# Four stages reordered and rebuffered in a four-layer graph network kernel

### What is the reference?

```python
edge_index = jnp.stack([src, dst])            # 106250 edges, 6250 nodes of 256 numbers
h = jnp.maximum(_layernorm(x, axis=-1), 0.0)
x = x + _L0_gnn_ref(h, edge_index, edge_attr_4, edge_attr_16, ...)
h = jnp.maximum(_layernorm(x, axis=-1), 0.0)
x = x + _L1_gnn_ref(h, src, dst, L1_gnn_W_src, L1_gnn_gamma, L1_gnn_beta)
h = jnp.maximum(_layernorm(x, axis=-1), 0.0)
x = x + _L2_gnn_ref(h, edge_index, edge_attr_64, L2_gnn_W, ...)
h = jnp.maximum(_layernorm(x, axis=-1), 0.0)
x = x + _L3_gnn_ref(h, edge_index, L3_gnn_W, ...)
...
# layer 0: messages from the sender's row, a radial net of the edge and four harmonics
m0e = tpw[:, 0] * x0 * sh0[:, None] + tpw[:, 3] * jnp.einsum('ecx,ex->ec', x1, sh1) * inv3
m1e = tpw[:, 1][:, :, None] * x0[:, :, None] * sh1[:, None, :] + tpw[:, 2][:, :, None] * x1 * sh0[:, None, None]
msg0 = jax.ops.segment_sum(m0e, rcv, num_segments=n)
...
# layer 1: mean of the senders' rows, batch norm
msgs = feat_src[src]
sums = jax.ops.segment_sum(msgs, dst, num_segments=n)
rst = sums / jnp.maximum(deg, 1.0)[:, None, None]
...
# layers 2 and 3: attention over incoming edges, then (layer 2 shown; layer 3 has no residual here)
h = out.reshape(n, HEADS * C) + bias
y = x + h
mu = jnp.mean(y, axis=-1, keepdims=True)
var = jnp.var(y, axis=-1, keepdims=True)
return (y - mu) * jax.lax.rsqrt(var + LN_EPS) * gamma + beta
```

### What was edited?

In `prepare`, VectorE mends the last gathered edges after 21 of the projection's 49 tiles instead of after 42, and the two blocks of bookkeeping come after 21 and 35 tiles instead of 7 and 21. In `convolve`, ScalarE's spread of the gathered rows is put half a batch earlier, ahead of the radial stages. In `aggregate`, batches have 8 steps, not 10; there are six banks of sums, not four, and four one-hot buffers, not two; the edge scores take one bank each; ScalarE copies the turned edge features first, then makes the one-hots two batches ahead, then copies the scores; and all engines' loops have bodies of 12 batches instead of 2 or 4. In `attend`, TensorE adds message, residual and bias in PSUM by multiplications with the identity and a row of ones, ScalarE and VectorE read the sum from there, VectorE makes the products one group ahead, and GpSimd has no work left.

```diff
 NB = ST // U
-U2 = 10
+U2 = 8
 NB2 = ST // U2
 UC = 8
 NBC = ST // UC
-SECOND, THIRD = 7, 21
-EU = 10
+SECOND, THIRD = 21, 35
+EU = 8
...
             c.inc(nc.vector.tensor_copy(k.dst_in[:, 0:4 * P], ps[2][:, 0:4 * P]))
             c.inc(nc.vector.tensor_copy(k.dst_in[:, 4 * P:Z * P], ps[3][:, 0:3 * P]))
             project(0, SECOND)
+            v.wait_ge(S[f"g{(Z - 1) % 3}"], 32 * ((Z - 1) // 3 + 1))
+            v.wait_ge(S["tl"], 32)
+            for t_, to, n in zip(tail, (extra, extrs), (LE * 16, LE * 4)):
+                last = to[(Z - 1) % 3][:, 0:n]
+                step(nc.vector.tensor_scalar(t_[:, :], t_[:, :], tailed[:, 0:1], None, ALU.mult))
+                nc.vector.scalar_tensor_tensor(out=last, in0=last, scalar=tailed[:, 1:2], in1=t_[:, :], op0=ALU.mult,
+                                               op1=ALU.add).then_inc(S["fx"], 1)
             v.wait_ge(S["ml"], 16)
             c.inc(nc.vector.tensor_copy(k.node_tile[:, :], row[:, :]))
...
             c.inc(nc.vector.memset(nt[:, NB - 1:NB, U], 0))
             c.inc(nc.vector.tensor_copy(nt[:, 0:NB - 1, U], ps[2][0:1, 1:NB]))
             step(nc.vector.tensor_copy(k.mask[:, :], ps[2][:, 64:64 + NB]))
-            project(THIRD, NT - G)
-            v.wait_ge(S[f"g{(Z - 1) % 3}"], 32 * ((Z - 1) // 3 + 1))
-            v.wait_ge(S["tl"], 32)
-            for t_, to, n in zip(tail, (extra, extrs), (LE * 16, LE * 4)):
-                last = to[(Z - 1) % 3][:, 0:n]
-                step(nc.vector.tensor_scalar(t_[:, :], t_[:, :], tailed[:, 0:1], None, ALU.mult))
-                nc.vector.scalar_tensor_tensor(out=last, in0=last, scalar=tailed[:, 1:2], in1=t_[:, :], op0=ALU.mult,
-                                               op1=ALU.add).then_inc(S["fx"], 1)
-            project(NT - G, NT)
+            project(THIRD, NT)
 
 
...
         W = D + 1
+        RING = 6
+        NF = (ET + EU - 1) // EU
         idx = [sb(f"idx{b}", [P, U2], I32) for b in range(4)]
         rows = [sb(f"rows{b}", [P, U2, W]) for b in range(4)]
-        sel = [sb(f"sel{b}", [P, U2, P]) for b in range(2)]
-        psA = es.enter_context(nc.psum_tensor(tag + "psA", [P, 4, 512], F32))
+        sel = [sb(f"sel{b}", [P, U2, P]) for b in range(4)]
...
+        psA = pt("psA", [P, RING, 512])
+        psF = pt("psF", [P, 512])
+        psS = pt("psS", [2 * H, 512])
...
-        def eras(eng, body):
-
-            for b in range(4):
-                body(b, b, 0, EU)
-            with eng.Fori(1, FT // EU // 4) as i:
-                for b in range(4):
-                    body(i * 4 + b, b, i, EU)
-            for t in range(FT // EU // 4 * 4, NB2):
-                body(t, t % 4, t // 4, EU if t < FT // EU else 1 if t == FT // EU else 0)
-
         i_sem, r_sem = [S[f"idx{b}"] for b in range(4)], [S[f"gat{b}"] for b in range(4)]
...
+        AGE = 12
+
+        def eras(eng, body):
+
+            for t in range(AGE):
+                body(t, t, 0, True)
+            with eng.Fori(1, NF // AGE) as i:
+                for c in range(AGE):
+                    body(i * AGE + c, c, i, True)
+            for t in range(NF // AGE * AGE, NB2):
+                body(t, t % AGE, t // AGE, t < NF)
+
+        def turns(c, i):
+
+            return i * (AGE // 4) + c // 4
...
-                g.wait_ge(i_sem[b], i * 16 + 16)
-                if later(i):
+            def gather(t, c, i, left):
+                b, n = c % 4, turns(c, i)
+                g.wait_ge(i_sem[b], n * 16 + 16)
+                if later(n):
                     g.wait_ge(S["mm"], (t - 3) * U2)
...
-            def multiply(t, b, i, left):
+                nc.tensor.matmul(psS[:, :], V[:, :], fT[:, b, :], start=True, stop=True).then_inc(S["em"], 1)
+
+            def multiply(t, c, i, left):
+                b, n = c % 4, turns(c, i)
                 if left:
-                    turn(t, b, i)
+                    turn(t, b, n)
                 pe.wait_ge(S["sel"], t + 1)
-                pe.wait_ge(r_sem[b], i * per + per)
+                pe.wait_ge(r_sem[b], n * per + per)
                 for u in range(U2):
-                    if later(i) or b * U2 + u >= 4:
-                        pe.wait_ge(S["acc"], t * U2 + (u - 3))
-                    nc.tensor.matmul(psA[:, (b * U2 + u) % 4, 0:W], sel[b % 2][:, u, :], rows[b][:, u, :], start=True,
+                    reach(pe, S["acc"], t * U2 + (u + 1 - RING))
+                    nc.tensor.matmul(psA[:, (c * U2 + u) % RING, 0:W], sel[b][:, u, :], rows[b][:, u, :], start=True,
                                      stop=True).then_inc(S["mm"], 1)
                 if left:
-                    attribute(t, b, i)
+                    attribute(t, b)
...
-            def one_hot(t, b, i):
-                reach(a, S["mm"], (t - 1) * U2)
+                a.dma_start(k.edge_tab[ds(t * EU, EU), :].rearrange("(n r) (h e) -> (r h) n e", r=2, h=H),
+                            res[:, b, :, :]).then_inc(e_sem[b], 16)
+
+            def one_hot(t, b):
+                reach(a, S["mm"], (t - 3) * U2)
                 for u in range(U2):
-                    ins = nc.scalar.activation(sel[b % 2][:, u, :], k.iota[:, :], ACT.Abs, bias=k.dst_in[:, ds(t * U2 + u, 1)],
+                    ins = nc.scalar.activation(sel[b][:, u, :], k.iota[:, :], ACT.Abs, bias=k.dst_in[:, ds(t * U2 + u, 1)],
                                                scale=-1.0)
                 ins.then_inc(S["off"], 1)
                 a.wait_ge(S["off"], t + 1)
-                nc.scalar.activation(sel[b % 2][:, :, :], sel[b % 2][:, :, :], ACT.Relu, bias=k.ones[:, 0:1], scale=-1.0
+                nc.scalar.activation(sel[b][:, :, :], sel[b][:, :, :], ACT.Relu, bias=k.ones[:, 0:1], scale=-1.0
                                      ).then_inc(S["sel"], 1)
 
-            def body(t, b, i, left):
-                if not (isinstance(t, int) and t == NB2 - 1):
-                    one_hot(t + 1, (b + 1) % 4, i)
-                leave(t, b, i, left)
-
-            one_hot(0, 0, 0)
+            def body(t, c, i, left):
+                if left:
+                    leave(t, c % 4, turns(c, i))
+                if not (isinstance(t, int) and t >= NB2 - 2):
+                    one_hot(t + 2, (c + 2) % 4)
+                if left:
+                    result(t, c % 4, turns(c, i))
+
+            one_hot(0, 0)
+            one_hot(1, 1)
             eras(a, body)
...
-            pairs(v, NB2, add)
+                    nc.vector.tensor_tensor(to, to, psA[:, (c * U2 + u) % RING, 0:W], ALU.add).then_inc(S["acc"], 1)
+
+            eras(v, add)
             v.wait_ge(S["acc"], ST)
...
             spread(0, 0, 0, 0)
+            spread(0, 0, 0, 1)
             scale(0, 0, 0, 0)
 
             def body(t, b, i):
+                if is_one(t + 1):
+                    spread(t + 1, 1 - b, i + b, 0)
+                if is_one(t + 2):
+                    stage(2, t + 2, b)
                 if is_one(t + 3):
                     stage(0, t + 3, 1 - b)
                     if is_one(t + 5):
                         rbf_load(a, t + 5, 1 - b)
-                if is_one(t + 2):
-                    stage(2, t + 2, b)
-                spread(t, b, i, 1)
                 scale(t, b, i, 1)
+                if is_one(t + 1):
+                    spread(t + 1, 1 - b, i + b, 1)
                 if is_one(t + 2):
                     stage(3, t + 2, b)
                 if is_one(t + 3):
                     stage(1, t + 3, 1 - b)
                 if is_one(t + 1):
-                    spread(t + 1, 1 - b, i + b, 0)
                     scale(t + 1, 1 - b, i + b, 0)
 
             batches(a, body)
...
+        NK = (G + 1) // 2
+        bias_row = sb("bias", [1, 2, D])
...
+        @block.tensor
+        def _(pe):
+            pe.wait_ge(S["row"], 64)
+            for t in range(NG):
+                pe.wait_ge(S["t"], t + 1)
+                pe.wait_ge(S["h"], t + 1)
+                reach(pe, S["n"], t - 1)
+                for n in range(NK):
+                    two = slice(2 * n, min(2 * n + 2, G))
+                    w = two.stop - two.start
+                    to = psY[:, t % 2, n, 0:w, :].rearrange("p g d -> p (g d)")
+                    nc.tensor.matmul(to, k.ident[:, :], wide(m[:, t % 2, two, :]), start=True, stop=False)
+                    nc.tensor.matmul(to, k.ident[:, :], wide(h[:, t % 2, two, :]), start=False, stop=False)
+                    nc.tensor.matmul(to, k.ones[0:1, :], wide(bias_row[0:1, 0:w, :]), start=False, stop=True
+                                     ).then_inc(S["y"], 1)
+
         @block.scalar
...
-                g.tensor_tensor(h[:, b], h[:, b], each(bias_row), ALU.add).then_inc(S["hb"], 1)
-                if not own:
-                    g.tensor_tensor(k.x[:, group(t), :], k.x[:, group(t), :], each(beta_row), ALU.add).then_inc(S["u"], 1)
+                if t + 1 < NG and not own:
+                    residual(t + 1)
+                a.wait_ge(S["ep"], t + 1)
```

(114 more changed lines are left out.)

81 lines of the change are left out of this document (31 added, 50 removed).

### Where does the old version spend its time?

One profiled execution on the slowest core, in us unless ns is written; L12 is line 12 of the kernel. 1 busy time (PEld: TensorE's weight loads), 2 busy tenths in 40 slices (PEclk: granted clock), 3 DMA queues, 4 the chain that ended last, 5 costly groups with the idle time before them and its releaser, 6 DMA issues. The chain is left out here.

```text
span 7198.1 us, 89817 instructions
## 1 busy us (share of the span) xinstructions
PE 4262.9 (59%) x18063; PEld 2876.2 (40%) x18064; DVE 4090.9 (57%) x8490; ACT 3105.2 (43%) x8988; POOL 3646.7 (51%) x3620
## 2 busy tenths in 40 slices
PE   4788888887545555555544555555523555565561
PEld 2566666665433333333332333333312333333330
DVE  4577777776532222222465666666685566666668
ACT  4688888886233333333422232333333333333332
POOL 2566666664035555555305555555542555555553
PEclk8899999999777777777776777677666777776775
DMA  6333333332033333333213333333302333333332
GB/s 222 82 80 82 81 82 81 82 82 67 25 99 102 100 102 101 101 99 102 89 59 106 105 107 104 105 107 106 106 18 71 104 105 106 104 107 106 108 94 75
DMA packets 676304, 677.45 MB, mean 94 GB/s; under 512 B 455363, under 2 KB 544608, under 8 KB 674324
## 3 DMA queue, kind: packets, MB, share of 16 engines
q0 software_dynamic: 173552, 491.76, 23.7%
q1 hardware_dynamic: 362583, 154.11, 8.3%
q10 hardware_dynamic: 139996, 29.88, 2.0%
HBM read 617.21 MB, written 57.70 MB: 94 GB/s over the span
## 5 line engine op out<-in xcount | busy, mean ns | idle before, releaser
L990 POOL DMA_INDIRECT g1rows<-rows,g1idx x880 | 834.5, 948 | 944.3 <-DMA g1idx<-src_of 326.2
L1905 POOL DMA_INDIRECT g2rows<-sender_rows,g2idx x880 | 848.5, 964 | 814.7 <-PE g2psA L1931 235.7
L1209 POOL DMA_INDIRECT c0rows<-rows,c0idx x880 | 936.7, 1064 | 609.7 <-DVE c0prod L1392 367.6
L1905 POOL DMA_INDIRECT g3rows<-sender_rows,g3idx x880 | 851.2, 967 | 735.7 <-issue 235.1
L1023 PE MATMUL g1psA<-g1rows,g1sel 128*128 128x257 f32 x1760 | 611.1, 495 | 692.0 <-DVE acc L1102 550.5
L1102 DVE TENSOR_TENSOR acc<-acc,g1psA 128x257 f32 x880 | 372.2, 423 | 1104.2 <-remote 654.0
L1238 ACT ACTIVATE c0z<-c0rows,c0sh 128x128 f32<-128x128 f32 x2640 | 792.5, 389 | 1.1 <-issue 1.0
L1023 PEld LDWEIGHTS g1psA<-g1rows,g1sel 128*128 128x128 f32 x1760 | 389.5, 242 | 882.6 <-DVE acc L1102 608.4
L2135 DVE TENSOR_TENSOR acc<-acc,g3psA 128x272 f32 x880 | 384.1, 436 | 506.5 <-remote 254.4
L2135 DVE TENSOR_TENSOR acc<-acc,g2psA 128x264 f32 x880 | 376.7, 428 | 518.4 <-remote 265.8
L1931 PE MATMUL g3psA<-g3rows,g3sel 128*128 128x272 f32 x1760 | 639.5, 501 | 42.0 <-DVE g3rows L2123 15.9
(11 more groups left out here) (422 smaller groups left out, 8239.0 us busy)
## 6 DMA issues: line engine op xcount, KB each, us to landing
g2bc<-dst_rows SPq DMA_DIRECT2D x55, 512.0 KB
g3bc<-dst_rows SPq DMA_DIRECT2D x55, 512.0 KB
g1f<-in_edge_attr SPq DMA_DIRECT2D x83, 320.0 KB
c0rows<-rows,c0idx POOLq DMA_INDIRECT x880
g1rows<-rows,g1idx POOLq DMA_INDIRECT x880
g2rows<-sender_rows,g2idx POOLq DMA_INDIRECT x880
g3rows<-sender_rows,g3idx POOLq DMA_INDIRECT x880
rbf_steps<-prep_extra POOLq DMA_DIRECT2D x7, 1024.0 KB, 9.3
```

What stands on the lines that cost most here:

```text
L990: g.indirect_dma_start(rows[b][:, u, 0:D], None, k.table, bass.IndirectOffsetOnAxis(ap=idx[b][:, u:u + 1], axis=0)).then_inc(r_sem[b], 16)
L1209: g.indirect_dma_start(rows[b][:, m, place(n), :], None, k.table, bass.IndirectOffsetOnAxis(ap=idx[b][:, 4 * m + n:4 * m + n + 1], axis=0) ...
L1905: g.indirect_dma_start(rows[b][:, u, 0:TW], None, k.sender_rows, bass.IndirectOffsetOnAxis(ap=idx[b][:, u:u + 1], axis=0)).then_inc(gas[b] ...
```

### How fast was the old version?

| | |
|---|---|
| measured time, median of 3 | 7203.03 us (7183.32 to 7209.8) |
| profiled execution | 7199.9 us, span 7198.1 us |
| PE, DVE, ACT, POOL busy | 59%, 57%, 43%, 51% of the span |
| mean granted TensorE clock | 0.773 of full |

### What happened to the run time?

The edit cost 1.3% of the run time.

| | before | after |
|---|---|---|
| median | 7194.35 us (7183.32 to 7209.8) | 7283.17 us (7259.89 to 7307.02) |
| ratio | | 1.0126 [1.0108, 1.0144] |
| profiled span | 7198.1 us | 7288.0 us |
| mean granted TensorE clock | 0.773 | 0.774 |

The change made the kernel slower by 1.26%, some 89 us. All of that is in one stage. Stages are told here by the first and the last of VectorE's adds in each of the two traces, the attention ends by VectorE's first and last operation on the node tiles; lengths in us.

The account below looks back on a forecast made before the run. It saw the first layer bound by engines waiting on each other above TensorE's 1271 us, the second by gathers and stalls on TensorE's sums; 75 + 130 + 40 = 245 us saved gave 6960 us, range 6800 to 7110.

Parts of the forecast that it names:

- 75 us less in the first layer: First layer: spreading half a batch earlier saves 75 us, taken as half of VectorE's 151.8 us wait for z.
- 130 us less in the second: Second layer: more banks, one-hot buffers and earlier one-hots let TensorE run through stalls of some 390 us; only 130 us taken.
- 40 us less at the two attention ends: Third and fourth layers' ends: less VectorE adding and waiting, minus the self term, saves about 20 us each, 40 us together.
- nothing for the preparation: Preparation before the first layer: its changes were counted as gaining nothing.
- a ring in the first layer: First layer: ScalarE waits 100.0 us for TensorE's radial sums, VectorE 151.8 us for z; the earlier spread cuts this.
- Its floor: First layer: once the mutual waits are cut, TensorE's 1271 us of busy time is the lower limit.
- The strongest way to the other side: Second layer: stalls come from gathers landing, costing 150 us more; other stages give 90, ending at 7265 us; no separate chance.
- where 17 were estimated: Fourth layer's end: the self term moves from GpSimd to VectorE at an estimated 17 us.
- 20.7 us for a beta add: Attention ends: VectorE's beta add, 29.1 us beside GpSimd, falls to 20.7 us or less, a gain of 8.4 us.
- the fourth layer's sum: Attention ends: 20.7 + 7.4 + 8.4 - 17, about 20 us, taken for each of the two.

### Why was the prediction wrong?

The prediction was 6960 us; the kernel took 7283.17 us against 7194.35 before. The sum was 75 us less in the first layer, 130 us less in the second, 40 us less at the two attention ends, and nothing for the preparation. The last three came out near their sizes or above them: the second layer gave 121 us, the ends 51, the preparation 14. The first layer lost 277 us where 75 were to be won. With the old order of ScalarE's work in the first layer put back and all else of the change kept, the kernel took 7016.35 us; with only that order changed in the kernel before it took 7477.54, 277 us more than before. With the old order the kernel is 56 us above the prediction, which counted on 75 us from the new one.

**The main cause.** With ScalarE's spread of the gathered rows half a batch earlier, GpSimd issues eight gathers on end where it issued two runs of four, and in the second half of such a run TensorE's semaphore signals come late: over the whole layer 52.8% of them come over 1 us after the matmul's recorded end, 2.6% before. VectorE's idle time ahead of the adds of TensorE's sums grew from 99.0 to 647.1 us in the first layer. Two runs bear this out. A memset of 1.39 us on GpSimd that parts the eights of the changed kernel, and nothing else, took 162 us back (7120.91 us). And the kernel before, its ScalarE order untouched, lost 517 us (7717.6 against 7200.7) when its gathers were made to run on in eights, a part of it through later rows. That the late signals are the whole of the 277 us isn't shown: no run has the new order with all eights parted.

**The step that failed.** The prediction saw the engines wait in a ring in the first layer, ScalarE for TensorE's radial sums and VectorE for z, the spread rows that ScalarE makes, and went on: "The change makes each spread half a batch earlier and cuts this ring. TensorE's 1271 us is then the floor". One of the two waits did go: VectorE's idle time ahead of its work on z fell from 254.2 to 4.6 us. (The other, ScalarE's ahead of its radial activations, did not: 167.1 and 172.8 us.) But the wait that went had kept VectorE's two blocks of products half a batch apart, and each four gathers start when a block of products sets rows free. In the traces near 1005 us, the products that free the rows end at 1003.35 and 1010.44 us before, 7.1 us apart; after, one batch's second block and the next batch's first end theirs at 1006.54 and 1011.63, 5.1 us apart, about as long as four gathers of 0.95 us with 0.30 us between them, so both fours run on. Then the signals of a half batch's sums arrive at the end of the run, VectorE stands, its next products are late, and GpSimd and ScalarE wait for them: ScalarE's idle time ahead of the spreads grew from 1.1 to 385.5 us. In VectorE's account from the first add to the last, 548 us of waiting came ahead of the adds and 265 went ahead of z (270.0 to 4.7), 283 net, for a stage 277 us longer. The prediction took a wait for a cost and didn't ask what the wait kept apart. Its floor was short too: the 1271 us are TensorE's busy time from 330 to 1790 us, while in the whole layer, from 236 to 1763 us, it was busy 1342 us.

**TensorE's clock** is part of the price and not the start of it. Its granted clock fell from 1.00 to 0.91 in the first layer's mean; in one batch it was 1.00 (2.4 GHz) while matmuls followed each other from 1011 to 1017 us, 0.50 (1.2 GHz) from 1020 to 1022 us, behind a stop of 3.23 us, and 1.00 again from 1023 us:

```profile
1020.11 1.22 PE L1333 MATMUL c0psA<-c0prod,c0selk 128*128 128x256 f32 x2 [3.23 <-DVE acc L1422]
...
1021.12 1.06 PE L1336 MATMUL c0psA<-c0prod,c0sel 128*128 128x256 f32 x2
...
1023.32 0.59 PE L1333 MATMUL c0psA<-c0prod,c0selk 128*128 128x256 f32 x2
```

Pairs of matmuls took 1.06 us there and 0.59 later. TensorE now stands 300.5 us ahead of its sums (2.8 before), 2.7 us on the mean of the 110 batches, and the same 6639 matmuls were busy 145 us longer. How much of that lies on the path wasn't separated from the rest. With the old order the clock is 1.00 again.

**The second layer** came near its size, 121 us for 130, but by which of its parts isn't shown: no run takes them one by one. Idle time that ended with TensorE freeing rows for the gathers fell from 314.8 to 147.3 us, as reasoned, while gaps of issue grew by 56; the idle time before the gathers is 842 us after 944. Groups of the kernel after, 1700 to 3800 us:

```profile
L1002 POOL DMA_INDIRECT g1rows<-rows,g1idx x880 | 834.4, 948 | 841.8 <-DMA g1idx<-src_of 331.3 <-issue 303.2 <-PE g1psA L1031 147.3
...
L1108 DVE TENSOR_TENSOR acc<-acc,g1psA 128x257 f32 x880 | 372.2, 423 | 980.6 <-remote 486.4 <-issue 289.4 <-PE g1psA L1031 132.7
```

There is a rival that the prediction did not name. Late signals are in this layer too, before and after. The gathers ran in tens and twenties before and run in eights and sixteens now, the latest tenth of TensorE's signals came over 16.4 us late before and over 6.9 us now (though 53% are over 1 us late now and 39% were), and VectorE's waits without a named releaser fell from 654.0 to 486.4 us. So the shorter batches may have won what was put down to more banks and earlier one-hots.

The strongest way to the other side that the prediction named was a loss of 150 us in this layer; it didn't come, and the loss lay where no doubt was put.

**The attention ends** gave 51 us for 40, 25 of them in the fourth layer, as reasoned. The add of message and residual on VectorE is gone, the beta add fell from 4163 to 2019 ns, and the self term came over at 14.1 us, where 17 were estimated. Groups of the kernel after, 7150 to 7289 us:

```profile
L2336 DVE TENSOR_TENSOR a3h<-a3mine,a3ex 128x1792 f32<-128x1792 f32 x7 | 14.1, 2020 | 0.0
...
L2367 DVE TENSOR_TENSOR x_nodes<-x_nodes,a3beta 128x1792 f32<-128x1792 f32 x7 | 14.1, 2019 | 0.0
```

The prediction took 20.7 us for a beta add that turned out to cost 14.1. For the third layer the size was right by luck. The prediction gave it the fourth layer's sum, but there no self term is in play and VectorE's beta add came over from GpSimd, 14.1 us more. What VectorE won beside its lost add of 17.8 us were the multiplication by gamma, 33.0 to 14.1 us, and the add to x, here in the kernel before (5285 to 5460 us) and after (5420 to 5570 us):

```profile
L2345 DVE TENSOR_TENSOR x_nodes<-x_nodes,a2y 128x1792 f32<-128x1792 f32 x7 | 32.3, 4621 | 0.2
...
L2370 DVE TENSOR_TENSOR x_nodes<-x_nodes,a2y 128x1792 f32<-128x1792 f32 x7 | 14.2, 2025 | 0.2
```

The Trainium skill, in "SBUF — State Buffer", section "SBUF: two separate sides", says that a VectorE operation with two SBUF inputs and a GpSimd operation that reads SBUF exclude each other for the length of the instruction; the traces agree in direction, 4163 ns in the stage where GpSimd adds and multiplies too and 2019 ns where it doesn't.

**Left open**: by what way the gathers hold up TensorE's signals inside the chip. It isn't their bytes: pieces of 64 B instead of rows of 1 KB moved 9 GB/s instead of 68 and left the kernel at 7321.52 us. Open too is what makes up the 98 us that the first layer still lost with the pause in place.

### What carries over to other kernels?

Before a wait is taken away, look at what it keeps apart: here 254 us of VectorE's waiting kept two runs of gathers from joining, and the order that removed it cost 277 us. Where an engine stands for a releaser that the profile doesn't name, set the semaphores' times against the recorded ends of the matmuls, and look at what GpSimd issues meanwhile. A change of many parts is best read stage by stage: here all other stages won 184 us together, and one order that can be put back alone lost 277.

### What did the runs show of the hardware that was not expected?

- TensorE's semaphore signals can come microseconds after the matmuls, many at once, when a run of indirect gathers ends: five signals of matmuls that start over 3.8 us came within 0.26 us, 0.28 us after the run's last packet. With fours of gathers parted by gaps of 0.8 to 2.6 us on GpSimd (nine gaps in ten) it hardly shows (2.6% over 1 us late), with eights in over 40% of the signals, and there in the second half of the run: 1.7% are late for matmuls that end in its first 2 us, 91.6% at 5 to 10 us. The second layer of the kernel before, with runs of ten and twenty, has it too: 39% over 1 us, one in ten over 16 us. VectorE's signals don't show it, ScalarE's hardly.
- The Trainium skill, in "Perfetto Trace Analysis", section "Tensor Engine Instruction (MATMUL, LD_WEIGHTS)", says that the end of a matmul is an estimate and that the signal is sent only once PSUM has acknowledged the bytes. The traces agree that end and signal are two events; that they lie over 6.3 us apart for the latest hundredth of the signals, in the first layer of the kernel after, is what this case adds.
- A pause on GpSimd made the kernel faster: 1.39 us more work a batch, 162 us less time.
- A gather's time on GpSimd doesn't hang on its bytes either: GpSimd's 860 operations of the first layer were busy 824.41 us with pieces of 64 B and 827.67 with rows of 1 KB.
